# Residual stream kept token-shifted: output projections split in two column halves, crossing tokens added inside their sums

## The edit

`hT`, `gT`, and in the second layer `cur` and `y`, now hold the stream with features 64 to 127 one column to the right, in 513 columns. The layer norm ahead of the layers writes `hT` shifted, in two instructions. Each wo and w2 matmul is split into one for output features 0 to 63 and one for 64 to 127, whose result goes one column further; the column that this leaves without a value is filled by small matmuls (`edges`) against a buffer `carry`, which holds zeros or the value that crosses from the first half of tokens to the second. The shift copies on ScalarE are gone. The result is stored by four DMAs in place of two, one of them from ScalarE's queue. The loads of the second layer's weights wait also for the first job's `v_cross` transfers. All sorting numbers of ATT and STEP are new, and with them part of the orders; `WARM` (matmuls whose result is not used) has 14 matmuls instead of 10.

```diff
-WARM = (1, 3, 6)
+WARM = (1, 3, 1, 6, 1, 2)
...
- 'load1': (13800, 14200, 14600, 15000, 15400, 15800),
+ 'load1': (269842, 269844, 269846, 269848, 269850, 269852),
...
-        sq = sb("sq", [P, TOK])
+        sq = sb("sq", [P, TOK + 1])
...
-        xf = sb("xf", [P, TOK])
-        cur = sb("cur", [P, TOK])
-        hT = sb("hT", [P, TOK])
+        cur = sb("cur", [P, TOK + 1])
+        hT = sb("hT", [P, TOK + 1])
+        carry = sb("carry", [P, 1 + 2 * LAYERS])
...
-        gT = part[:, 0, 0:2, :].rearrange("p n t -> p (n t)").bitcast(F32)
+        gT = part[:, 0].rearrange("p n t -> p (n t)").bitcast(F32)[:, 0:TOK + 1]
...
+        def stream_cols(job):
+            half = JOBS[job][1]
+            return slice(HALF * half, HALF * half + HALF + half)
+        def carried(job, n):
+            layer, half = JOBS[job]
+            return 1 + 2 * layer + n if half else 0
...
                 if what == "load1":
                     if n == 0:
                         sp.wait_ge(a_st, 2 * len(ST_UNITS))
+                        sp.wait_ge(f_v_cross, after(f_v_cross, 0, 32))
                     load_weights(1, n, layer1_in)
                 if what == "job" and k == STEP[n]["cross"]:
                     cross_v(n)
             for half in range(2):
-                cols = slice(HALF * half, HALF * half + HALF)
+                first = HALF * half
                 sp.wait_ge(f_next, after(f_next, len(JOBS) - 2 + half, 1))
-                sp.dma_start(out[:, cols], y[:, cols]).then_inc(y_out, 16)
-            sp.wait_ge(y_out, 32)
+                sp.dma_start(out[0:64, first:first + HALF], y[0:64, first:first + HALF]).then_inc(y_out, 16)
+                if half == 0:
+                    sp.dma_start(out[64:P, 0:HALF - 1], y[64:P, 1:HALF]).then_inc(y_out, 16)
+            sp.wait_ge(y_out, 64)
         @block.gpsimd
...
-            for dst, val in ((kT[:, :, 0:WIN], 0.0), (hT[:, 0:1], 0.0), (v_own[:, :, :, FD:FD + 1], 1.0),
+            for dst, val in ((kT[:, :, 0:WIN], 0.0), (hT[:, 0:1], 0.0), (hT[:, TOK:TOK + 1], 0.0),
+                             (cur[:, 0:1], 0.0), (cur[:, TOK:TOK + 1], 0.0), (carry[:], 0.0), (v_own[:, :, :, FD:FD + 1], 1.0),
...
-                def shift(dst, src, done):
-                    a, b = HALF * half, HALF * half + HALF
-                    first = max(a, 1)
-                    act.copy(dst[0:64, a:b], src[0:64, a:b]).then_inc(done, 1)
-                    act.copy(dst[64:P, first:b], src[64:P, first - 1:b - 1]).then_inc(done, 1)
-                if k == STEP[j]["shift"]:
-                    if layer == 0:
-                        act.wait_ge(ln_out[LN_FFN + half], 1)
-                    else:
-                        act.wait_ge(f_next, after(f_next, j - 2, 1))
-                    shift(hT, cur if layer else xf, f_shift)
-                if k == STEP[j]["midshift"]:
-                    act.wait_ge(f_mid_zero, 1)
-                    act.wait_ge(f_mid, after(f_mid, j, 1))
-                    shift(gT, mid, f_mid_shift)
...
+            act.wait_ge(f_next, after(f_next, LAST_JOB, 1))
+            act.dma_start(out[64:P, HALF - 1:TOK], y[64:P, HALF:TOK + 1]).then_inc(y_out, 16)
...
             def step(j, k):
                 layer, half = JOBS[j]
                 cols = half_cols(j)
-                res = cur if layer else xf
+                into = stream_cols(j)
+                wide = into.stop - into.start
                 for w in range(2 * HT):
                     if k == STEP[j]["norm"][w]:
...
                                           ALU.mult).then_inc(f_norm, 1)
                 if k == STEP[j]["mid"]:
                     dve.wait_ge(f_wo, after(f_wo, j, HT))
-                    dve.tensor_tensor(mid[:, cols], res[:, cols], ps[:, BANK_G, 0:HALF], ALU.add).then_inc(f_mid, 1)
+                    dve.tensor_tensor(gT[:, into], hT[:, into], ps[:, BANK_G, 0:wide], ALU.add).then_inc(f_mid, 1)
+                    if half == 0:
+                        at = carried(j + 1, 0)
+                        dve.tensor_copy(carry[64:P, at:at + 1], ps[64:P, BANK_G, HALF:HALF + 1]).then_inc(f_carry, 1)
                 if k == STEP[j]["ln_scale"]:
                     if j == 0:
                         dve.wait_ge(layer_in, N_LAYER)
...
                     if layer == LAYERS - 1:
                         dve.wait_ge(f_mid, after(f_mid, j, 1))
-                        dve.tensor_tensor(cur[:, cols], mid[:, cols], x1T[:, cols], ALU.add).then_inc(f_both, 1)
+                        dve.tensor_tensor(cur[0:64, cols], gT[0:64, cols], x1T[0:64, cols], ALU.add).then_inc(f_both, 1)
+                        first = max(into.start, 1)
+                        dve.tensor_tensor(cur[64:P, first:into.stop], gT[64:P, first:into.stop],
+                                          x1T[64:P, first - 1:into.stop - 1], ALU.add).then_inc(f_both, 1)
+                    if j == 0:
+                        dve.wait_ge(ln_cent[LN_LAYER], 1)
+                        dve.tensor_scalar(gT[64:P, 0:1], b2[64:P, 0:1], -1.0, None, ALU.mult).then_inc(f_edge, 1)
                     for c, (_, w) in enumerate(HCH):
                         dve.wait_ge(f_w1, after(f_w1, j, w1_done(j, 1, c)))
                         dve.wait_ge(f_gelu, after(f_gelu, j, c + 1))
...
                 if k == STEP[j]["next"]:
                     dve.wait_ge(f_w2, after(f_w2, j, 1))
                     if layer == LAYERS - 1:
-                        dve.wait_ge(f_both, half + 1)
-                    to, skip = (y, cur) if layer == LAYERS - 1 else (cur, mid)
-                    dve.scalar_tensor_tensor(to[:, cols], ps[:, BANK_G, 0:HALF], b2[:, layer:layer + 1], skip[:, cols],
+                        dve.wait_ge(f_both, 2 * half + 2)
+                    if j == 0:
+                        dve.wait_ge(f_edge, 1)
+                    to, skip = (y, cur) if layer == LAYERS - 1 else (hT, gT)
+                    dve.scalar_tensor_tensor(to[:, into], ps[:, BANK_G, 0:wide], b2[:, layer:layer + 1], skip[:, into],
                                              ALU.add, ALU.add).then_inc(f_next, 1)
+                    if half == 0:
+                        at = carried(j + 1, 1)
+                        dve.tensor_copy(carry[64:P, at:at + 1], ps[64:P, BANK_G, HALF:HALF + 1]).then_inc(f_carry, 1)
                 if layer == 0 and k == STEP[j]["xf"]:
-                    ln_scale(LN_FFN + half, xf)
-                    if j == 0:
-                        dve.memset(gT[64:P, 0:1], 0.0).then_inc(f_mid_zero, 1)
+                    n = LN_FFN + half
+                    _, cent, _ = ln_place(n)
+                    dve.wait_ge(ln_rstd[n], 1)
+                    dve.wait_ge(fills, N_FILLS)
+                    for rows, moved in ((slice(0, 64), 0), (slice(64, P), 1)):
+                        dve.tensor_tensor(hT[rows, cols.start + moved:cols.stop + moved], cent[rows], rstd[rows, cols],
...
             def step(j, k):
                 layer, half = JOBS[j]
+                def edges(j, n):
+                    at = carried(j, n)
+                    if at:
+                        pe.matmul(ps[0:64, BANK_G, HALF:HALF + 1], ident[:, 0:64], carry[:, 0:1],
+                                  start=False, stop=True, skip_group_check=True)
+                    pe.matmul(ps[64:P, BANK_G, 0:1], ident[:, 64:P], carry[:, at:at + 1],
+                              start=False, stop=True, skip_group_check=True)
                 for w in range(2 * HT):
                     if k == STEP[j]["outputs"][w]:
...
                             pe.wait_ge(a_x1, 2)
                         if j and i == 0:
                             pe.wait_ge(f_next, after(f_next, j - 1, 1))
+                        if half and i == 0:
+                            pe.wait_ge(f_carry, 2 * layer + 2)
                         for c in range(CH):
-                            last = pe.matmul(ps[:, BANK_G, P * i:P * i + P], wo[layer][:, c, :], oT[:, c, P * i:P * i + P],
-                                             start=(c == 0), stop=(c == CH - 1), skip_group_check=True)
+                            for rows, moved in ((slice(0, 64), 0), (slice(64, P), 1)):
+                                top = P * i + moved
+                                last = pe.matmul(ps[rows, BANK_G, top:top + P], wo[layer][:, c, rows], oT[:, c, P * i:P * i + P],
+                                                 start=(c == 0), stop=(c == CH - 1), skip_group_check=True)
+                            if c == 0 and i == 0:
+                                edges(j, 0)
                         last.then_inc(f_wo, 1)
                         if j == LAST_JOB:
                             keep_warm(5 * i, BANK_LATE_WARM)
                 if k == STEP[j]["center"]:
                     if j == 0:
-                        pe.wait_ge(ln_out[LN_FFN + 1], 1)
-                    pe.wait_ge(f_mid_zero, 1)
-                    pe.wait_ge(f_mid_shift, after(f_mid_shift, j, 2))
```

(207 more changed lines are left out.)

## What the kernel has to compute

```
def shift_token(t):                       # features 64..127 come from the token before
    t1, t2 = jnp.split(t, 2, axis=-1)
    t2 = jnp.pad(t2, ((0, 0), (1, 0), (0, 0)))[:, :-1]
    return jnp.concatenate([t1, t2], axis=-1)

def _layer(x, ...):
    h = shift_token(x)
    q, k, v = split(h @ wqkv)
    o = local_attention(rotary(l2norm(q) * qs, l2norm(k) * ksc), v)   # 8 heads of 64, windows of 64, look back one
    x = x + o @ wo
    h = shift_token(x)
    h = layernorm(h) * lg + lb
    a, g = split(h @ w1 + b1)
    x = x + (a * gelu(g)) @ w2 + b2
    return x

x = x + causal_attention(layernorm(x))    # 16 heads of 8, decay bias: the first part
y = layernorm(x)
for l in range(2):
    y = _layer(y, ...)
x = x + y
```

## Baseline

| what | value |
|---|---|
| time, median of 3 runs | 172.95 us (172.6 to 172.98) |
| the profiled execution's own time | 172.59 us |
| its span on the slowest core (core 4) | 170.7 us |
| spans of the 8 cores | 169.0 to 170.7 us |
| PE busy | 157.6 us, 92% |
| DVE busy | 126.2 us, 74% |
| ACT busy | 116.4 us, 68% |
| POOL busy | 56.1 us, 33% |
| chain that ended last | PE 70%, ACT 11%, DVE 11%, issue 3%, DMA 2% |

### One profiled run, no edit

How to read it: one execution, slowest core, us unless ns; L and a number is a source line. 1 busy time by engine, 2 the same in 40 slices (tenths; PEclk the granted TensorE clock), 3 DMA queues, 4 the chain that set the end, 5 groups by cost and what they waited for, 6 DMA issues and landing times.

```text
span 170.7 us, 4476 instructions; the slowest of 8 cores (169.0 to 170.7 us)
## 1 busy us (share of the span) xinstructions
PE 157.6 (92%) x1702; PEld 106.0 (62%) x1702; DVE 126.2 (74%) x273; ACT 116.4 (68%) x240; POOL 56.1 (33%) x119
## 2 busy tenths in 40 slices
PE   7999989899999999988996999997989999999893
PEld 7566548566545345756654776565766577688781
DVE  6779794679885686865799569897869987982052
ACT  3297710787769889778567876658797759974370
POOL 6789086610111287000088000465000681000000
PEclk9999996999999999999999999999999999999998
DMA  5671750344000003670000300005000004000000
GB/s 123 164 155 46 207 162 2 121 132 125 11 0 5 0 1 84 184 226 8 4 0 18 79 4 0 0 4 126 1 4 0 0 0 95 4 13 21 6 0 31
DMA packets 7982, 9.24 MB, mean 54 GB/s; under 512 B 1614, under 2 KB 6296, under 8 KB 7960
## 3 DMA queue, kind: packets, MB, share of 16 engines
q1 hardware_dynamic: 7560, 8.94, 20.0%
q10 hardware_dynamic: 400, 0.00, 0.1%
HBM read 4.99 MB, written 0.26 MB: 31 GB/s over the span
## 4 chain that ended last, share of the span: by engine, by line
PE 70%; ACT 11%; DVE 11%; issue 3%; DMA 2%; POOL 0%; SPq 0%; DVEq 0%; ACTq 0%
PE ps L1269 9%; PE ps L1567 8%; PE ps L1436 6%; PE ps L1286 5%; PE ps L1535 5%; PE ps L1485 5%; PE ps L1509 4%; DVE negm L1137 4%; PE ps L1409 3%; PE ps L1360 3%; PE ps L1616 3%; PE ps L1541 2%; PE ps L1581 2%; PE ps L1299 2%; PE ps L1275 2%
## 5 line engine op out<-in xcount | busy, mean ns | idle before, releaser
L832 POOL TENSOR_TENSOR work<-work 128x512 f32<-128x512 f32 x16 | 20.3, 1273 | 55.9 <-DVE work L1230 49.9
L1269 PE MATMUL ps<-mats,work 128*128 128x128 f32 x160 | 24.3, 279 | 1.6 <-ACT work L1029 0.5
L1269 PEld LDWEIGHTS ps<-mats,work 128*128 128x128 f32 x160 | 17.7, 141 | 11.2 <-issue 5.1
L942 ACT ACTIVATE pT<-ps 128x384 f32<-128x384 f32 (+1 forms) x48 | 22.8, 525 | 2.4 <-PE ps L1418 2.0
L1137 DVE TENSOR_REDUCE negm<-ps 128x1 f32<-128x384 f32 (+3 forms) x40 | 20.1, 561 | 2.2 <-PE ps L1366 2.0
L1286 PE MATMUL ps<-mean_w 128*128 128x128 f32 x98 | 15.4, 311 | 1.4 <-POOL mean_w L731 1.0
L1286 PEld LDWEIGHTS ps<-mean_w 128*128 128x128 f32 x98 | 14.3, 220 | 3.2 <-issue 1.2
L995 ACT ACTIVATE work<-ps 128x512 f32<-128x512 f32 x16 | 9.5, 596 | 5.7 <-PE ps L1567 5.6
L1246 DVE TENSOR_REDUCE nm<-ps 128x4 f32<-128x512 f32 x16 | 11.0, 686 | 3.0 <-PE ps L1616 3.0
L1230 DVE TENSOR_TENSOR work<-ps,f_rot 128x256 f32<-128x256 f32 x32 | 11.9, 415 | 1.6 <-ACT work L995 1.6
L1485 PEld LDWEIGHTS ps<-v_cross,work 128*64 128x64 f32 x128 | 8.6, 137 | 6.4 <-ACT work L1029 3.6
(11 more groups left out here) (170 smaller groups left out, 358.5 us busy)
## 6 DMA issues: line engine op xcount, KB each, us to landing
v_cross<-v_own SPq DMA_DIRECT2D x6, 260.0 KB, 3.2
qkP<-part SPq DMA_DIRECT2D x12, 128.0 KB
rope<-in_rope SPq DMA_DIRECT2D x1, 512.0 KB, 4.7
wqkv<-in_wqkv SPq DMA_DIRECT2D x1, 512.0 KB
qkP<-in_wqkv SPq DMA_DIRECT2D x1, 512.0 KB
w<-in_w SPq DMA_DIRECT2D x1, 341.0 KB
qkP<-in_w SPq DMA_DIRECT2D x1, 341.0 KB
mats<-in_mats SPq DMA_DIRECT2D x1, 320.0 KB, 5.3
```

The lines of the kernel that those rows point to most:

```text
L832: pool.tensor_tensor(r[:, u, :], t1[:, u % 2, :], t2[:, u % 2, :], ALU.add).then_inc(f_rope, 1)
L942: act.activation(pT[:, vg % 2, 2 * odd + par, col:col + width], ps[:, st_bank(m), 0:width], ACT.Exp).then_inc(a_exp, 1)
L1269: last = pe.transpose(bank[:, P * t:P * t + P], src(t), ident)
```

## Expected

TensorE, busy 92% of the span and holding 70% of the last-ending chain, was taken to set the time; 0.93 + 0.8 + 0.6 - 1.0 = 1.3 us less, from 172.95 to 171.6 us, range 169.6 to 173.4 us.

## Measured

New time over old: 0.9862, so faster.

The kernel became faster: 170.54 us median (170.19 to 171.04, 4 runs) against 172.96 us, a ratio of 0.9862 with a 95% interval of 0.983 to 0.9894, so 2.4 us less. The forecast was 171.6 us, 1.35 us less. On another chip the new kernel unchanged gave a ratio of 0.992 (0.9886 to 0.9953). The medians leave out the executions in which cores of a die ran at a lower granted clock, and stretches are read on core 2, whose granted clock from 78 to 158 us was 1.00 in every profile.

What follows compares the result with a forecast made beforehand.

Steps and rivals of the forecast that it cites:

- the two copies of the last job: Last job, first copy's start to centring matmul: nothing else fills the 0.98 us wait; all but about 0.05 us goes, 0.93 us gained.
- the first and third job regain half: Shift copies between wo and layer norm, some 0.8 us per job; other jobs' matmuls can replace them, so 0.4 us each.
- the shift ahead of the projections: ScalarE's shift copies before the projections: claimed not on the chain, so no term in the sum.
- the split of wo and w2: Doubled matmuls on different 64 output columns start 0.01 us apart and run side by side; counted as nothing.
- the edges: Twelve one-column matmuls, 24 records: 1.4 to 3.3 us of TensorE work, 1.0 us paid, about 0.3 us in the last job.
- VectorE's additions: Small copies and split additions on VectorE, claimed to be mostly off the chain; no term in the sum.
- the new order is worth 0.6 us: New sorting closes some TensorE idle time between 76 and 98 us, where it was busy 19.8 of 22 us: 0.6 us gained.
- the late loads: Second layer's weight loads, made to wait: needed only by the third job, so counted as nothing.
- the output's last transfers: Output stores at the end of the kernel: claimed to run in parallel, counted as nothing.

## Looking back

### Why the prediction was right, and where it was not

The prediction said 171.6 us, faster, for 170.54 us measured. The direction held, and so did the main mechanism, that without ScalarE's shift copies the matmul behind an addition starts earlier. But the terms of the sum did not lie where it put them, and that the total came near is in part luck. Too much was counted for the last job's copies and for the new order, too little for the copies of the other jobs and nothing for those ahead of the projections.

The main cause of the gain is that ScalarE's shift copies no longer stand between an addition and the matmul that reads it, in an order of instructions made for their absence. With two copies between wo and the layer norm put back into the new kernel, the layers (from the last step of the first attention to the end) took 95.13 us instead of 93.06 us: 2.07 us, more than the 1.70 us that the layers gained in all. TensorE's waits for these copies came to 2.3 us, and in the new kernel there is no such wait. It needs both parts of the change. The shifted stream in the old order took 176.85 us, 3.9 us more than before; the new order on the old structure 174.58 us, 1.6 us more; both together 170.54 us, 2.4 us less.

- **That the two copies of the last job, 0.98 us, come back almost whole (0.93 us): wrong.** Put back, they cost 0.35 us there. Five matmuls that only keep TensorE busy stand between wo and the layer norm's centring matmul in TensorE's order. With them the centring starts 1.10 us after the residual addition, where the copies had made it 1.49 us. Even this was spent: from the last gated values to the final sum (VectorE's last instruction, which makes the output), where w2 and its edges lie, the new kernel took 1.43 us, the kernel before 1.28 us and the new kernel without the edges 1.31 us; and from the final sum to the end of the span, where the output is stored, it took 3.13 instead of 2.80 us. From its residual addition on, the last job took 12.38 us, 12.36 before. The prediction read the wait that ended last and not what stood next behind it.
- **That the first and third job regain half, 0.4 us each, and the second nothing: right in kind, wrong in place and too small.** Together 1.72 us came back, for 0.8 us counted. Of the copies put back between wo and the layer norm, 0.83 us fell behind the second job's addition, 0.85 us behind the third's and 0.04 us behind the first's. The second job's pair was not on the chain before, but its removal let the centring follow after 0.48 us instead of 1.66 us.
- **That the shift ahead of the projections was not on the path: not so in the new order.** On the old structure in the new order TensorE waited 1.8 us for these copies, 1.3 us of it in the layers. What the whole structure takes from the layers in that order, 2.65 us, exceeds the 2.07 us of the other copies even after the edges are paid. These copies were not put back alone.
- **That the split of wo and w2 costs nothing: right for the matmuls in the new order, open in the old.** In the last job wo took 1.90 us split and without edges, and 1.89 us before (155.25 to 157.14 us). The Trainium skill, "TensorE: Matmul & The Clock Gate", section "The mechanism" of its part on packing small matmuls, says that each tile of the array can hold other weights and that such tiles overlap, with starts some 4 ns apart; the trace agrees, with the starts of a pair of edges 0.01 us apart. In the old order the split and the edges together cost 1.86 us; how much of that is the split was not tried alone.
- **That the edges cost 1.4 to 3.3 us of TensorE, 1.0 us paid: mis-sized.** The kernel without them took 0.69 us less in the layers, and 0.83 us less up to the final sum. A set of edges adds 0.12 us, whether it holds two or one, since a pair runs side by side: 0.96 us for the eight sets. But little of it fell into waits, where the prediction had half of it fall; a price too high and a share too low nearly made each other good.
- **That VectorE's additions are mostly off the chain: wrong in the old order, not tried in the new.** In the old order the kernel without them took 1.35 us less in the layers. The new order sorts the two multiplications of the layer norm's output behind the normalisation that TensorE waits for; what the additions still cost there, no run shows. A multiplication over 64 partitions takes 0.44 us, one over 128 partitions 0.43 us, so that splitting one instruction in two doubles its time. The Trainium skill, "VectorE: DVE Perf Modes", section "Why `tensor_reduce` can't reduce along partition axis", has VectorE stream along the free dimension with each of the 128 partitions a lane of its own; the trace agrees.
- **That the new order is worth 0.6 us: wrong as a term of its own.** Alone it costs 0.95 us in the layers. Only together with the shifted stream, which frees it of the copies, is it a gain.
- **That the late loads cost nothing: right.** Without their wait the layers took 93.07 us, and with it 93.07 us.
- **That the output's last transfers run in parallel and cost nothing: wrong.** From the final sum to the end of the span the eight cores took 2.57 to 2.83 us before and 3.08 to 3.29 us after, some 0.4 us more. Only up to the final sum is the layers' gain 2.03 us.
- The rest of the 2.4 us, some 0.7 us beyond the layers, lies in the first 75 us and in which core came last, and it did not come again: on another chip the new kernel took 171.37 us, 1.6 us less than the kernel before there (172.97 us), with the same 93.1 us in the layers.

### What to carry to other kernels

When every engine's instructions have a fixed order, a structural change and its order are one change: here each alone lost 1.6 to 3.9 us, and both gained 2.4 us. Before counting a removed wait as time won, look for what stands next ahead of the waiting instruction in its own engine's order, filler matmuls included. To judge such a change, cut the span at an event that both kernels have: the layers repeated to a few tenths of a us from core to core, while the start before them moved by 1.5 us and more. Cut once more ahead of the output's stores, since a gain and a loss can hide in one stretch: here the last job's 0.31 us and the stores' 0.33 us.

### What the runs showed of the hardware that was not expected

- A one-column f32 matmul with a 64-column weight load of 0.137 us is free beside its twin on the other 64 output columns: a set of two such matmuls (four records) added 0.12 us to a running sequence, and so did a set of one. Eight sets cost 0.83 us up to the final sum.
- The start of the program varies far more than the layers. In one profile of the new kernel the second x1T addition began between 74.28 and 77.77 us, depending on the core, and the stretch behind it took 93.0 to 93.13 us on all eight. On the latest of them, core 2, the list of TensorE's waits up to 78 us (line waited for, us in total, times, longest) and the stretch from 30 to 50 us (us, then busy us of PE, PEld, DVE, ACT and POOL, granted clock, DMA share, GB/s) read

```profile
PE ps L1418 <- DMA qS<-mT: 1.1, 1, 1.1
...
30.00:50.00 20.00, 18.46 (x328) 10.89 (x322) 14.13 (x33) 12.62 (x31) 4.68 (x19) 0.91 0.32 81
```

and on the earliest, core 4,

```profile
30.00:50.00 20.00, 19.16 (x335) 11.02 (x332) 16.80 (x39) 14.57 (x35) 5.50 (x24) 1.00 0.20 61
```

The late core had waited 1.1 us for a small transfer of row maxima, up to 34.27 us, and had the mean granted clock at 0.91 in that stretch. It was 0.58 from 36 to 38 us, 0.57 from 38 to 40 us and 1.00 in the rest, that is, TensorE ran for most of those 4 us at 1.2 GHz instead of 2.4 GHz. Core 4 had neither. Whether the wait brings the lower clock was not tried, and other cores came late at the full clock.
